# Products with B by 64x64 diagonal pieces in place of scaled copies of u and transposes, and sums over states with channels on partitions, in a Mamba, cross-attention and routed-FFN decoder layer

### Which function is being tuned?

```python
xc, z = jnp.split(jnp.einsum('bld,ed->ble', x, in_proj_w), 2, axis=-1)
xs = silu(conv(xc) + conv_b)
dt, Bm, Cm = jnp.split(jnp.einsum('bld,rd->blr', xs, x_proj_w), [dt_rank, dt_rank + d_state], axis=-1)
dt = jax.nn.softplus(jnp.einsum('blr,dr->bld', dt, dt_proj_w) + dt_proj_b)
deltaA = jnp.exp(dt[..., None] * A)
deltaBx = dt[..., None] * Bm[:, :, None, :] * xs[..., None]
def step(h, inputs):
    dA, dBx, c = inputs
    h = dA * h + dBx
    y = jnp.einsum('bdn,bn->bd', h, c)
    return (h, y)
y = ys.transpose(1, 0, 2) + D * xs
y = y * jax.nn.silu(z)
return jnp.einsum('bld,ed->ble', y, out_proj_w)
```

### What was edited?

- A unit is now one chunk, two states and two sequences, where it was one chunk, one state and four sequences; the scan keeps its 512 columns.
- There is no scaled u. GpSimd makes, once per block and pair of states, diagonal pieces of 64x64 with B on the diagonal, `diag`. The product with B is now `matmul` with a chunk of `uT` as weights (64 rows of tokens at a time) and `diag` as moving operand (two states by 64 columns), in two halves with `sum_states` between them; the second half waits for the first on a semaphore.
- `sum_states` now has the identity as weights and the ring's 256 columns of each state as moving operand, so y keeps channels on partitions. z is computed with channels on partitions too, and gated y goes straight to the output projection.
- The ring has 8 buffers in place of 10, and the decays lie in 3 double buffers in place of 6 single ones.

```diff
 NP_ = 9
 DM = D // 4
-RING = 10
+RING = 8
 SUM_LAG = 4
 POOL_LAG = 2
-DECAYS = 6
+DECAYS = 3
 SLOTS = 3
 LEAD = 2
 PAIRS = 3
-SCALED = 3
 TAPS_AT = (2, 7, 9)
-AHEAD_A, AHEAD_P = 1, 2
+HALF = 64
+DIAG_AT = 44
 XIN_AT = 7
-BY_ACT = 3
-Y_AT = 3
-GATE_AT = 6
+Y_AT = 34, 36
+GATE_AT = 37, 39
 NEG = -3.0e38
 OFF = -1.0e30
 
 
-SCAN_ROWS = 2 * SCALED + 2 * PAIRS + RING + DECAYS
+DIAG_COLS = NS * G * HALF
+SCAN_ROWS = DIAG_COLS // T + 2 * PAIRS + RING + 2 * DECAYS
 CONV_ROWS = 6
 SCAN_COLS = (SCAN_ROWS + CONV_ROWS) * T
 FRONT_COLS = SCAN_COLS + 2 * C * T
...
@@ -158,12 +157,22 @@
 
 def chunk_of(u):
 
-    return 2 * (u // (2 * NS)) + u % 2
-
-
-def state(u):
-
-    return u % (2 * NS) // 2
+    return 2 * (u // (2 * NS)) + u % 4 // 2
+
+
+def pair_of(u):
+
+    return u % (2 * NS) // 4
+
+
+def seqs_of(u):
+
+    return range(2 * (u % 2), 2 * (u % 2) + 2)
+
+
+def first_unit(c):
+
+    return 2 * NS * (c // 2) + 2 * (c % 2)
 
 
 def rows_of(i, u):
...
@@ -676,12 +685,13 @@
         zeroed = sems.named("zeroed")
         alog_exp = sems.named("alog_exp")
         diag_made = sems.named("diag_made")
+        half_made = sems.named("half_ident_made")
 
         cv = Carve(arena)
-        su = cv.f32(SCALED * 2 * T).rearrange("p (s b k d) -> p s b k d", s=SCALED, b=G, k=2)
+        diag = cv.f32(DIAG_COLS).rearrange("p (n b j) -> p n b j", n=NS, b=G)
         Cb = cv.f32(PAIRS * 2 * T).rearrange("p (s k t) -> p s k t", s=PAIRS, k=2)
         ring = cv.f32(RING * T).rearrange("p (s t) -> p s t", s=RING)
-        decays = cv.f32(DECAYS * T).rearrange("p (s t) -> p s t", s=DECAYS)
+        decays = cv.f32(DECAYS * 2 * T).rearrange("p (s o n b t) -> p s o n b t", s=DECAYS, o=2, n=2, b=2)
         assert cv.at <= SCAN_ROWS * T
         spectrum = Spectrum(sems, psum, kr_d, arena[:, SCAN_ROWS * T:SCAN_COLS], sh)
...
@@ -705,8 +716,7 @@
         ctxn = cv.f32(G * CTX).rearrange("p (b d) -> p b d", b=G)
         mask8, maskb, ones, none = cv.u8(T), cv.bf16(T), cv.bf16(P), cv.bf16(P)
         tmask8, tmb = cv.u8(G), cv.f32(G)
-        xs, zs = sh.xs, [z.rearrange("p c t -> p (c t)").rearrange("p (b e) -> p b e", b=G)
-                            for z in (sh.z_early, sh.z_late)]
+        xs, zs = sh.xs, [sh.z_early, sh.z_late]
         dtr_bc = cv.f32(T)
         dtr, bc = dtr_bc[0:R], dtr_bc[R:R + 2 * NS]
...
@@ -750,19 +760,6 @@
 
         def bx_slot(i, u):
             return bx_ps[:, (i * C * NS + u) % SLOTS]
-
-        def group_of_u(eng, i, g):
-
-            if g >= C * NS // 2:
-                i, g = i + 1, g - C * NS // 2
-            if i == NB:
-                return None
-            par, cp, n, at = i % 2, g // NS, g % NS, (i * C * NS // 2 + g) % SCALED
-            need(eng, "bt", i, 1)
-            if n == 0:
-                need(eng, "uT", i, 2 * cp + 2)
-            need(eng, "bx", i, 2 * (g - SCALED) + 2)
-            return su[:, at], uT[par][:, 2 * cp:2 * cp + 2], bT[par][:, :, n:n + 1]
...
 
-                if name[0] == "z":
-                    b = int(name[-1])
-                    ps = bank(name)
-                    for k in range(DH):
-                        mm = pe.matmul(ps, xT[:, k, b * L:(b + 1) * L], win[:, k, DI:2 * DI],
-                                       start=k == 0, stop=k == DH - 1)
-                    mm.then_inc(S["in_mm"], 1)
-                elif name[:2] == "yt":
+                if name[0] == "z" or name[:2] == "xc":
                     c = int(name[-1])
-                    ps = bank(f"y{c}")
-                    need(pe, "yg", i, c + 1)
-                    for b in range(G):
-                        mm = pe.transpose(ps[:, b * L:(b + 1) * L], yg[:, c, b * P:(b + 1) * P], ident)
-                    mm.then_inc(S["yt_mm"], 1)
-                elif name[:2] == "xc":
-                    c = int(name[-1])
-                    e0 = c * P
+                    e0 = c * P + DI * (name[0] == "z")
                     ps = bank(name)
                     if name == "xc0":
...
@@ -1080,21 +1063,24 @@
                     pe.matmul(ps, xa1[0:CT2 + 1, b * L:(b + 1) * L], wf1, start=False, stop=True)\
                         .then_inc(S["film_mm"], 1)
 
-            def times_b(i, u):
+            def times_b(i, u, half):
 
                 if u >= C * NS:
                     i, u = i + 1, u - C * NS
                 if i == NB:
                     return
-                g = u // 2
-                if u % 2 == 0:
-                    need(pe, "su_a", i, g + 1)
-                    need(pe, "su_p", i, g + 1)
-                j, w = before(i, u, SLOTS)
-                need(pe, "scan", j, w + 1)
-                at = (i * C * NS // 2 + g) % SCALED
-                for b in range(G):
-                    mm = pe.transpose(bx_slot(i, u)[:, b * L:(b + 1) * L], su[:, at, b, u % 2], ident)
+                c, p, rows = chunk_of(u), pair_of(u), slice(HALF * half, HALF * half + HALF)
+                o = bx_slot(i, u).rearrange("p (n b t) -> p n b t", n=2, b=2)
+                if half == 0:
+                    need(pe, "diag", i, p + 1)
+                    need(pe, "uT", i, c + 1)
+                    j, w = before(i, u, SLOTS)
+                    need(pe, "scan", j, w + 1)
+                else:
+                    need(pe, "bx", i, 2 * u + 1)
+                for b in seqs_of(u):
+                    mm = pe.matmul(o[:, :, b % 2, rows], uT[i % 2][rows, c, b * P:(b + 1) * P],
+                                   diag[rows, 2 * p:2 * p + 2, b], start=True, stop=True)
                 mm.then_inc(S["bx"], 1)
 
             def sum_states(i, par, u):
@@ -1104,26 +1090,23 @@
                 if i < 0:
                     return
                 need(pe, "hc", i, u + 1)
-                c, n = chunk_of(u), state(u)
+                c = chunk_of(u)
                 y = y_ps[c % 2]
-                if n == 0:
+                if u == first_unit(c):
                     need(pe, "y", i, c - 1)
-
-
-                    pe.matmul(y, none[0:1], ones[0:1][:, None, :].to_broadcast([1, G, P]), start=True, stop=False)
-                    for b in range(G):
-                        pe.matmul(y[:, b * P:(b + 1) * P], xs[par][:, c, b * L:(b + 1) * L], diag_d[:, c],
-                                  start=False, stop=False)
-                for b in range(G):
-                    mm = pe.matmul(y[:, b * P:(b + 1) * P], ring[:, slot(i, u), b * L:(b + 1) * L], ident,
-                                   start=False, stop=n == NS - 1 and b == G - 1, is_transpose=True)
+                    pe.matmul(y, diag_d[:, c], xs[par][:, c], start=True, stop=False)
+                cols = slice(seqs_of(u)[0] * L, seqs_of(u)[0] * L + 2 * L)
+                for n in range(2):
+                    mm = pe.matmul(y[:, cols], ident, ring[:, slot(i, u), 2 * n * L:2 * (n + 1) * L], start=False,
+                                   stop=u == last_unit(c) and n == 1)
                 mm.then_inc(S["nsum"], 1)
 
             def iteration(i, par, front, back):
                 names = which_steps(i)
                 for u in range(C * NS):
-                    times_b(i, u + LEAD)
+                    times_b(i, u + LEAD, 0)
                     sum_states(i, par, u - SUM_LAG)
+                    times_b(i, u + LEAD, 1)
                     if not back and u in TAPS_PE:
                         setup.sum_taps(pe, TAPS_PE[u])
                     if i == 1 and u in SPECTRUM_AT["pe"]:
@@ -1143,7 +1126,8 @@
             pe.wait_ge(diag_made, C)
             setup.wait_done(pe)
             for u in range(LEAD):
-                times_b(0, u)
+                times_b(0, u, 0)
+                times_b(0, u, 1)
             all_blocks(iteration, NB)
             for u in range(SUM_LAG):
...
@@ -1231,9 +1215,6 @@
                     act.copy(kT, tile_ps("k")).then_inc(S["kT"], 1)
                 elif name in ("y2", "y3"):
                     read_y(i, c)
-                elif name[:2] == "yt":
-                    need(act, "yt_mm", i, c + 1)
-                    act.copy(yg[:, c], tile_ps(f"y{c}")).then_inc(S["ygT"], 1)
                 elif name[:2] == "sm":
                     score_h = score_of(i, c)
...
@@ -1276,28 +1257,23 @@
                     need(act, "o_mm", i - 1, 2)
                 act.copy(yg[:, c], y_ps[c % 2]).then_inc(S["y"], 1)
 
-            def scale_u(i, g):
-                group = group_of_u(act, i, g)
-                if group:
-                    scaled, u_t, by = group
-                    for b in range(BY_ACT):
-                        a = act.activation(scaled[:, b], u_t[:, :, b * P:(b + 1) * P], ACT.Identity, scale=by[:, b])
-                    a.then_inc(S["su_a"], 1)
+            def decay(i, par, u):
+                c, n = chunk_of(u), 2 * pair_of(u) + u % 2
+                if u == first_unit(c):
+                    need(act, "dt", i, c + 1)
+                if u % 2 == 0:
+                    j, w = before(i, u, 2 * DECAYS - 1)
+                    need(act, "scan", j, w + 1)
```

(96 more changed lines are left out.)

### What did one profiled run look like?

One profiled execution on the slowest core, in us unless ns is written; L12 is line 12 of the kernel. 1 busy time (PEld: TensorE's weight loads), 2 busy tenths in 40 slices (PEclk: granted clock), 3 DMA queues, 4 the chain that ended last, 5 costly groups with the idle time before them and its releaser, 6 DMA issues. The chain is left out here.

```text
span 1142.9 us, 14550 instructions; the slowest of 8 cores (1125.3 to 1142.9 us)
## 1 busy us (share of the span) xinstructions
PE 891.5 (78%) x4638; PEld 618.2 (54%) x4638; DVE 788.0 (69%) x1894; ACT 595.2 (52%) x1150; POOL 539.0 (47%) x537
## 2 busy tenths in 40 slices
PE   1662998679997899986799777863838599989884
PEld 0221785577666767655677656532314355656553
DVE  4896755987788966689977998459331436656764
ACT  3383789976889754779776667223102022112110
POOL 0045678796765864665797776400020212221220
PEclk9865999889876788988899877985867889999997
DMA  6004134232331231232142322126020010010000
GB/s 171 0 2 132 39 97 92 56 87 80 93 90 38 56 102 38 74 91 56 38 121 74 99 50 54 47 92 177 15 64 0 1 33 1 1 51 1 19 1 37
DMA packets 23659, 67.61 MB, mean 59 GB/s; under 512 B 4571, under 2 KB 6044, under 8 KB 22816
## 3 DMA queue, kind: packets, MB, share of 16 engines
q1 hardware_dynamic: 23006, 65.18, 21.7%
q10 hardware_dynamic: 578, 1.51, 0.5%
HBM read 56.33 MB, written 10.36 MB: 58 GB/s over the span
## 5 line engine op out<-in xcount | busy, mean ns | idle before, releaser
L1552 POOL TENSOR_TENSOR arena<-arena 128x512 f32<-128x512 f32 x256 | 325.7, 1285 | 116.6 <-DVE arena L1457 115.7
L1457 DVE TENSOR_TENSOR_SCAN arena<-arena,psum 128x512 f32<-128x512 f32 x256 | 299.6, 1206 | 76.6 <-ACT arena L1295 42.8
L1097 PE MATMUL psum<-arena 128*128 128x128 f32 x1024 | 180.8, 306 | 64.4 <-DVE arena L1457 30.1
L1097 PEld LDWEIGHTS psum<-arena 128*128 128x128 f32 x1024 | 136.5, 158 | 105.6 <-issue 52.0
L1295 ACT ACTIVATE arena<-arena 128x508 f32<-128x508 f32 x256 | 175.3, 715 | 6.9 <-DVE arena L1457 6.8
L1118 PE MATMUL psum<-arena 128*128 128x128 f32 x1024 | 173.6, 299 | 0.0
L1284 ACT ACTIVATE arena<-arena 128x256 f32<-128x256 f32 x384 | 166.4, 501 | 12.6 <-PE psum L1097 12.5
L1118 PEld LDWEIGHTS psum<-arena 128*128 128x128 f32 x1024 | 138.7, 157 | 0.5 <-issue 0.5
L1559 POOL TENSOR_TENSOR arena<-arena 128x256 f32<-128x256 f32 x128 | 79.7, 623 | 14.8 <-PE psum L1097 14.7
L2026 POOL TENSOR_SCALAR arena<-arena 128x4 f32<-128x4 f32 x20 | 4.9, 245 | 139.0 <-DVE arena L1888 139.0
L1754 PE MATMUL psum<-arena 128*128 128x512 f32 x128 | 61.7, 643 | 1.4 <-ACT arena L1845 1.4
(11 more groups left out here) (232 smaller groups left out, 1546.4 us busy)
## 6 DMA issues: line engine op xcount, KB each, us to landing
arena<-bc_scratch SPq DMA_DIRECT2D x64, 512.0 KB, 5.0
arena<-in_xT_dram SPq DMA_DIRECT2D x4, 512.0 KB, 5.9
bc_scratch<-arena SPq DMA_DIRECT2D x8, 256.0 KB
arena<-in_x_dram SPq DMA_DIRECT2D x4, 512.0 KB, 6.3
x_scratch<-arena SPq DMA_DIRECT2D x4, 512.0 KB, 6.1
arena<-in_w_dram SPq DMA_DIRECT2D x2, 1024.0 KB
arena<-x_scratch SPq DMA_DIRECT2D x4, 512.0 KB, 6.2
out_dram<-arena SPq DMA_DIRECT2D x4, 512.0 KB, 2.7
```

Of the source, the lines that this page charges most:

```text
L1097: mm = pe.transpose(bx_slot(i, u)[:, b * L:(b + 1) * L], su[:, at, b, u % 2], ident)
L1457: dve.tensor_tensor_scan(ring[:, slot(i, u)], decays[:, (i * C * NS + u) % DECAYS], bx_slot(i, u), 0.0, ALU.mult, ALU.add).then_inc(S["sca ...
L1552: pool.tensor_tensor(h, h, Cb[:, rows_of(i, u) % PAIRS, state(u) % 2], ALU.mult).then_inc(S["hc"], 1)
```

### What were the times without the change?

| what | value |
|---|---|
| time, median of 2 runs | 1135.25 us (1131.45 to 1139.05) |
| the profiled execution's own time | 1144.66 us |
| its span on the slowest core | 1142.9 us |
| PE (TensorE matmul) busy | 891.5 us (78%), 4638 instructions |
| PEld (TensorE weight load) busy | 618.2 us (54%) |
| DVE (VectorE) busy | 788.0 us (69%) |
| ACT (ScalarE) busy | 595.2 us (52%) |
| POOL (GpSimd) busy | 539.0 us (47%) |
| spans of the 8 cores | 1125.3 to 1142.9 us |
| mean granted TensorE clock of the cores | 0.850 to 0.878 |
| first to last start of a scan | 112.0 to 721.9 us |

### Did it help?

Run time went up by 18.0%.

| what | before | after |
|---|---|---|
| median of all runs | 1134.19 us (10 runs) | 1348.52 us (11 runs) |
| ratio of the two, 95% interval | 1 | 1.1804 (1.1732 to 1.1875) |
| span of the profiled core | 1142.9 us | 1348.0 us |
| first to last start of a scan | 112.0 to 721.9 us | 111.4 to 926.4 us |

The kernel became 18% slower. The span grew by 205 us and the stretch of the scans by the same 205 us, so all of it lies in that stage. Medians here are of all runs, while ratios are of fast runs alone, without those in which a die of four cores ran longer at a lower granted clock, and in the experiments they are taken to the kernel before as measured beside them, 1142.6 us.

A forecast was written before the change was run, and what follows sets the result against it. It took TensorE to bound the scan stage: 565 us of new matmuls plus 173 us other work less about 20, about 720 us, plus 25 us waits made 745 us, 135 more, so 1268 us for the kernel, between 1200 and 1325.

The forecast's parts named there:

- the direction and the place: Whole kernel: slower by over 2% at chance 0.93, with the scan stage growing 135 us to 745 us.
- TensorE's extra passes: Scan stage: ordinary float32 products leave two records per call, adding 260 us of TensorE work at full clock over 256 units.
- the rest is nearly unchanged: Outside the scan stage: time stays nearly the same, so the stage's 135 us more gives 1268 us.
- TensorE's waits: Scan stage: 25 us of waits added to TensorE's about 720 us, giving a 745 us stage.
- TensorE's other work: Scan stage before: 527 less 354 us of two transposing groups leaves 173 us; turns and seeds take about 20 away.
- the new matmuls: Scan stage, products with B and sums: 1.9 us a unit at full clock, 565 us in total at clock 0.86.
- The rival in the prediction: Scan stage: 64-row products cost no more than transposes, sums add 0.45 us a unit; about 1105 us (faster by over 2%: 0.03).
- what the relief is worth: Scan stage: with ScalarE's 384 scalings (166.4 us) removed, most of the scan's 42.8 us of waits for decays should go.
- the second half's wait for the first: Scan stage, product with B: a wait between its halves, counted among the 25 us of waits.

### Why the kernel became slower, and where the prediction was wrong

**The main cause.** The change took work off ScalarE and GpSimd and put it on TensorE, the engine that the stage of the scans already followed. Ordinary float32 matmuls leave two records where a transpose leaves one, and at the same number of streamed columns they take twice the time: 0.87 us at full clock for a unit's sums as two products of 256 columns, 0.44 us as four transposes of 128. With the product with B and the sum over states both put back to transposing matmuls, and the rest of the change kept, the kernel took 1139.0 us, 0.9967 times the time before (0.9921 to 1.0012), where the changed kernel took 1348.5 us. With the products alone put back it took 1200.3 us, with the sums alone 1291.8 us: 148 and 57 us of the increase. As ratios to the time before these are 0.129 and 0.050 of the 0.180.

**Right: the direction and the place.** The prediction said that TensorE's extra passes make the kernel slower, and that the rest is nearly unchanged. The stretch from the first to the last scan grew by 205 us and the span by 205 us. The 25 us that it put down for TensorE's waits were near, too: no matmul was in flight for 31 us of the stage.

**Wrong, the step that put the time out of the range: TensorE's other work.** The prediction took the stage's 527 busy us of TensorE, subtracted the profile's busy times of the two transposing groups (180.8 and 173.6 us, 354 us together), and called the remaining 173 us the other work. But the busy time of a group counts the drain of its last matmul, which overlaps the next group. The timeline of the kernel before has groups of four transposes that show 0.60 us each and start 0.44 us apart; 512 such groups times 0.16 us are some 80 us counted twice. From start to start the two groups took 276 us and the other work 252 us. With 276 in place of 354, the prediction's own sum is 565 + (527 - 276 - 20) = 796 us for TensorE, where 785 were measured, and with its 25 us of waits the stage comes to 821 us, where it lasts 816. That one term is 78 us, nearly the whole distance from 1268 to 1348 us; that the rest fits so well is in part luck, as the next point shows.

**Right in sum, for reasons that cancel: the new matmuls.** The prediction gave 1.9 us to a unit at full clock and 565 us to the stage at a clock of 0.86; from start to start they took 549 us, at 0.90. At the measured clock its 486 us of work would have been 540. Inside it:

- In groups between which the rows don't change, a record of 128 columns takes 0.111 us (eight in 0.89) and one of 256 columns 0.217 (four in 0.87), so eight and four are 1.76 us, not 1.9.
- Left out was a cost of changing rows. With all 128 rows in each half of the product, at the same records, order and waits, the kernel took 1281.1 us, 67 us less than changed (some of it by a clock of 0.96 in place of 0.90); at full clock the sums fell from 1.06 to 0.87 us and a single half from 0.64 to 0.44. So each change between these matmuls of 64 and of 128 rows cost 0.195 us; next to transposes it was less (with the sums alone put back to transposes, a unit's sums took 0.585 us between halves of 64 rows, against 0.437 where the products were transposes too). The Trainium skill states it under "TensorEngine Tiling (Array Packing)", Key Properties: "Changing tiling mode (not just tile) drains the TensorE". That each change cost 0.195 us agrees with it. The trace of the kernel before already had it: two records of a 64-row product of 512 columns (L991) that stood between groups of 128 rows took 1.05 us (193.20 to 194.25), where two of 128 rows took 0.86.

```profile
192.67 0.60 PE L1118 MATMUL psum<-arena 128*128 128x128 f32 x4
193.20 1.12 PE L991 MATMUL psum<-arena 64*128 64x512 f32 x2
194.25 0.66 PE L1097 MATMUL psum<-arena 128*128 128x128 f32 x4
```

- Left out was also a gain. The second half of one unit and the first half of the next, on different 64 rows, ran beside each other: eight records in 0.65 us, where with 128 rows they took 0.89. Wherever other matmuls stood between the halves, they didn't meet, and each took 0.64 us: 157 groups in the stage were of eight records and 183 of four.

**The rival in the prediction.** It said that if a product of 64 rows cost no more than a transpose, only the sums would grow, this would fit into the idle time, and the kernel would take about 1105 us. With the products as transposes and the sums as ordinary products, the kernel took 1200.3 us. So even with that premise granted, 1105 us would not have come: the sums grew from 138 to 230 us, 92 us more, where TensorE had been without a matmul for 82.

**Wrong: what the relief is worth.** The prediction expected most of the scan's 42.8 us of waits for ScalarE's decays to go. They were 61.5 us after the change, and 46.7 us where TensorE had its transposes again and ScalarE its lighter load (busy 315 us of the stage, where it was 469). ScalarE's queue stood at a copy of y until TensorE's sums were done, 4.39 us in one such place, and the next decay stood behind that copy; in 20 of the 21 waits of the scan for a decay in that run, ScalarE had last stood at an instruction that reads a result of TensorE. Lighter work did not bring forward what stood behind such a wait. ScalarE could not run far ahead in its spare time either: its decays waited 58.9 us for the scan to free a buffer, where it had been 6.8 us before. So with TensorE's work put back, freeing ScalarE and GpSimd bought nothing that can be measured (ratio 0.9967). Whether the rest of the change, the new order of units, the smaller ring and the scan's wait for two decays at once, hid a small gain was not tested by itself.

**Not a cause: the second half's wait for the first.** In the changed kernel this wait came to 2.1 us in the whole trace. And with the products as transposes in the same two places with the same waits, the kernel was 148 us faster than the changed one.

**What stays open.** Why the clock fell more often when the sums alone were transposes again is not settled. Over the eight cores, the time of the stage at a granted clock of 0.5 was 96 to 128 us in the changed kernel and 181 to 242 us there, which kept that kernel from the 1225 to 1250 us that I had expected. It goes along with the changes of rows (48 to 57 us with all 128 rows) and also with transposing sums (76 to 83 us with the products alone put back, 116 to 135 with both, 106 to 130 in the kernel before); that either causes it was not shown.

### What carries over to other kernels?

Before moving work to TensorE, count records and columns of each form in the trace: at the same columns, a float32 product costs twice a float32 transpose. Price groups of matmuls, and what is left beside them, from start to start in the timeline; busy times of several groups can't be subtracted from the engine's total, since drains overlap. Avoid alternating between 64-row and 128-row matmuls, or keep the halves on different rows next to each other, where they overlap. Relieve an engine only after looking at what its queue stands behind.

### What did the runs show of the hardware?

- A change from 64 to 128 rows or back cost 0.195 us at full clock between ordinary float32 matmuls, about half of it on either side; four transposes of 128 rows between halves of 64 rows took 0.585 us where they took 0.437 among themselves.
- Two streams of float32 matmuls on different 64 rows run beside each other: 0.65 us for eight records of 128 columns, where four take 0.64 and eight of 128 rows 0.89. The Trainium skill's "TensorEngine Tiling (Array Packing)", Key Properties, says that different tiles can load weights and multiply in parallel; this trace agrees.
- The two records of an ordinary float32 product of 512 columns take 0.86 us, 1.68 ns a column, which is four cycles at 2.4 GHz. The Trainium skill's "FP8 and Floating Point Precision", TensorE Precision Notes, says that true FP32 takes "4 passes through PE array"; this trace agrees. A float32 transpose of 128 columns takes 0.109 us, two cycles a column.
- A TensorE with little idle time can still fall to half clock. With the sums alone turned back, it was busy for 24.06 of the 25 us before 565.00, at full clock, with the last gap, 0.77 us, ahead of 562.83; it then ran at a granted clock of 0.50 (1.2 GHz) for 24 us, with 23.83 of them busy.
